# Second layer's projections by pairs of tiles with split operands, and the value bias taken through Wo

### Which function is being tuned?

```python
x = x + attn0(xn) + moe0(xn)                 # layer 0: linear attention, 8 experts, top 2
xn = layernorm(x)                            # stage "d" from here
q = xn @ Wq + bq;  k = xn @ Wk + bk;  v = xn @ Wv + bv
scores = xn @ Wg.T                           # router of layer 1, 8 experts
probs = softmax(q k^T / sqrt(32))            # in blocks of 64 tokens, 8 heads: stage "e"
out = (probs v) @ Wo + bo
x = x + out + moe1(xn)                       # each expert takes its best 512 tokens: stage "f"
```

### What does the change do?

Stage d now goes by 16 units of two tiles. The weights of queries, keys, values and router lie in one tensor and are split once, inside stage c, into a high part (ScalarE) and a low part (VectorE). The transposed activations are split likewise, and every product is three float32r matmuls: 256 columns wide for queries and keys, 264 for values and scores together. Normalisation moves from VectorE to ScalarE, as do the copies of values and scores. The value bias is no longer added to the values: since the rows of `probs` sum to one, it is multiplied once with Wo and added to the output bias. x is stored without bias, and POOL adds the combined bias in stage e. POOL's gathers may run 8 tiles ahead in place of 4. TensorE's and ScalarE's loops in stage d are unrolled.

```diff
+            def bias_of_values():
+                pe.wait_ge(wq1_r, 3)
+                pe.wait_ge(y_sb, ST0)
+                for c in range(DC):
+                    last = pe.matmul(bank[7][:, 0:D], bv1_b[:, c, :], wo1_s[:, c, :], start=c == 0, stop=c == DC - 1)
+                last.then_inc(bo1_ps, 1)
+            def transpose_unit(u):
+                pe.wait_ge(xn_r, NT + 2 * (u + 1))
...
+            def queries_keys(u):
+                pe.wait_ge(xlo_d, u + 1)
+                for b in range(2):
+                    if u >= 1:
+                        pe.wait_ge(qk1_sb, 4 * (u - 1) + 2 * (b + 1))
+                    for j in (2 * b, 2 * b + 1):
+                        k = 0
+                        for c in range(DC):
+                            for w, x in ((wq1_hi, d_hi), (wq1_hi, d_lo), (wq1_lo, d_hi)):
+                                last = pe.matmul(bank[2 + b][:, j % 2 * D:(j % 2 + 1) * D], w[:, c, j * P:(j + 1) * P],
+                                                 x[:, u % 2, c, :], start=k == 0, stop=k == 3 * DC - 1)
+                                k += 1
+                    last.then_inc(qk1_ps, 1)
+            def values_scores(u):
...
+                for i in range(2):
+                    k = 0
+                    for c in range(DC):
+                        for x, w in ((d_hi, wq1_hi), (d_lo, wq1_hi), (d_hi, wq1_lo)):
+                            last = pe.matmul(bank[4 + u % 2 * 2 + i][:, 0:D + E], x[:, u % 2, c, i * P:(i + 1) * P],
+                                             w[:, c, 2 * D:3 * D + E], start=k == 0, stop=k == 3 * DC - 1)
...
+            for u in range(NU + 1):
+                if u < NU:
+                    transpose_unit(u)
+                if u >= 1:
+                    queries_keys(u - 1)
+                    values_scores(u - 1)
@@ scalar: splitting the weights in stage c, and stage d
+                if t == 20:
+                    act.wait_ge(consts_b, 16 * 9)
+                    act.activation(wq1_hi[:, :, :], wqkv1_s[:, :, :], ACT.Copy).then_inc(wq1_r, 1)
...
+            for u in range(NU + 2):
+                if 1 <= u < NU + 1:
+                    high_xT(u - 1)
+                if u < NU:
+                    root_unit(u)
+                    normal_unit(u)
+                if u >= 2:
+                    keep_queries_keys(u - 2)
+                    keep_values_scores(u - 2)
@@ vector
+                if t == 22:
+                    dve.wait_ge(wq1_r, 1)
+                    dve.tensor_tensor(wq1_lo[:, :, :], wqkv1_s[:, :, :], wq1_hi[:, :, :].bitcast(F32), ALU.subtract)\
+                       .then_inc(wq1_r, 1)
+                    dve.tensor_copy(bv1_b[:, :, :], over_last(bv1_c[:, :], P)).then_inc(wq1_r, 1)
...
+            def low_xT(u):
+                dve.wait_ge(aT_sb, NT + u + 1)
+                if u >= 2:
+                    dve.wait_ge(vs_ps, u - 1)
+                dve.tensor_tensor(d_lo[:, u % 2, :, :], bank[u % 2][:, :].rearrange("p (c n) -> p c n", c=DC),
+                                  d_hi[:, u % 2, :, :].bitcast(F32), ALU.subtract).then_inc(xlo_d, 1)
+            dve.wait_ge(bo1_ps, 1)
+            dve.tensor_tensor(bo1_s[:, :], bo1_s[:, :], bank[7][:, 0:D], ALU.add).then_inc(bo1_ps, 1)
+            for u in range(NU + 1):
+                if u < NU:
+                    combine(u, 0)
+                    combine(u, 1)
+                    moments_unit(u)
+                    scale_unit(u)
+                if u >= 1:
+                    low_xT(u - 1)
@@ pool, stage d: the gathers alone
-            for t in range(XB - 1):
+            for t in range(NT):
                 gather_y(t)
-            for t in range(NT):
-                if t + XB - 1 < NT:
-                    gather_y(t + XB - 1)
-                elif t + XB - 1 == NT:
-                    clear_v(0)
-                pool.wait_ge(x1_r, t + 1)
-                if t >= 2:
-                    pool.wait_ge(sd.xb_out[t % 2], 16 * (t // 2))
-                pool.tensor_tensor(d_xb[:, t % 2, :], d_x[:, t % XB, :], bo1_s[:, :], ALU.add).then_inc(sd.xb, 1)
+            clear_v(0)
@@ pool, stage e
             def add_x(s):
+                pool.wait_ge(xbl[s.par], 16 * (s.half + 1))
+                pool.tensor_tensor(e_xb[:, s.par, :], e_xb[:, s.par, :], bo1_s[:, :], ALU.add).then_inc(bo1_r, 1)
+                pool.wait_ge(bo1_r, s.t + 1)
                 pool.wait_ge(y1_sb, s.t + 1)
-                pool.wait_ge(xbl[s.par], 16 * (s.half + 1))
                 pool.tensor_tensor(e_y[:, s.t % 4, :], e_y[:, s.t % 4, :], e_xb[:, s.par, :], ALU.add).then_inc(fin_r, 1)
```

More of the change, by code:

```diff
@@ L92, in two_layers @@
     x1_d = nc.dram_tensor("x_layer1", [N, D], F32).ap()
-    xb1_d = nc.dram_tensor("x1_plus_bias", [N, D], F32).ap()
+    xc1_d = nc.dram_tensor("x1_complete", [N, D], F32).ap()
     def rows(dram, t, lo=0, hi=D):
@@ L114, in sem2 @@
             return [sem(name + "_even"), sem(name + "_odd")]
-        wqkv0_s = sb("wqkv0_s", [P, DC, KVR + D])
         wo0_s = sb("wo0_s", [P, DC, D])
-        wqkv1_s = sb("wqkv1_s", [P, DC, 3 * D])
         wo1_s = sb("wo1_s", [P, DC, D])
-        wg1_s = sb("wg1_s", [P, DC, E])
         bq0_s = sb("bq0_s", [P, DC])
         bqk1_s = sb("bqk1_s", [P, 2 * DC])
-        bv1_s = sb("bv1_s", [P, D])
+        bv1_c = sb("bv1_c", [P, DC])
+        bv1_b = sb("bv1_b", [P, DC, P])
         bo0_s = sb("bo0_s", [P, D])
@@ L136, in two_layers @@
         bit_i = sb("bit_i", [P, NT + 1], I32)
+        wqkv0_s, wq1_hi = sb_twice("wqkv0", [P, DC, KVR + D])
+        wqkv1_s, wq1_lo = sb_twice("wqkv1", [P, DC, 3 * D + E])
         r1, r1s = sb_twice("r1", [P, E, 2 * DC * H])
@@ L284, in two_layers @@
         a_x = work([XP, 2, D])
-        class S:
-            def __init__(self, first):
-                self.first = first
         x_in = [sem(f"x_loaded_{i}") for i in range(XP)]
@@ L308, in two_layers @@
         x1_out, x1_late = [sem(f"x1_stored_{i}") for i in range(4)], sem("last_x1_stored")
[L309 to L312, removed]
+        xn1_out, x1c_out = sem2("xn1_stored"), sem2("complete_x1_stored")
         XB = 4
@@ L350, in two_layers @@
         y_out = [sem(f"y_stored_{i}") for i in range(XB)]
[L355 to L365, removed]
+        NU, DB = NT // 2, 4
+        d_x = work([DB, 2, D], reset=True)
+        d_st, d_mv = work([2, 2, 6]), work([2, 2, 2])
+        d_sd, d_rs, d_nm = work([2, 2]), work([2, 2]), work([2, 2])
+        d_y = [r3f[:, o:o + 4 * TOPK * D].rearrange("p (b k n) -> p b k n", b=4, k=TOPK) for o in (0, N)]
+        d_xn = rt[:, 3 * L // 2:3 * L // 2 + 4 * D].rearrange("p (b i n) -> p b i n", b=2, i=2)
+        d_hi, d_lo = (rts[:, o:o + 4 * D].rearrange("p (b c n) -> p b c n", b=2, c=DC)
+                      for o in (3 * L // 2 + 4 * D, 3 * L // 2 + 8 * D))
+        dy_in = [sem(f"expert_rows_gathered_{i}") for i in range(4)]
         x1_r = sem("x1_complete")
-        qk1_ps, qk1_sb, v1_ps, v1_sb = sem("qk1_in_psum"), sem("qk1_ready"), sem("v1_in_psum"), sem("v1_ready")
-        sc_ps, sc_sb, sc_kept = sem("scores_in_psum"), sem("scores_ready"), sem("scores_kept")
+        qk1_ps, qk1_sb, vs_ps, v1_sb = sem("qk1_in_psum"), sem("qk1_ready"), sem("values_scores_in_psum"), sem("v1_ready")
+        xlo_d, sc_kept = sem("xT_low_ready"), sem("scores_kept")
+        wq1_r, bo1_r, bo1_ps = sem("wqkv1_split"), sem("bias_added_to_x1"), sem("bias_of_values_in_psum")
         NP = NH1 // 2
@@ L491, in _ @@
                 load_w1_0(e)
-            for dst, src in ((wqkv1_s[:, :, :], wqkv1.rearrange("(c p) n -> p c n", p=P)),
+            for dst, src in ((wqkv1_s[:, :, 0:3 * D], wqkv1.rearrange("(c p) n -> p c n", p=P)),
                              (wo1_s[:, :, :], wo1.rearrange("(c p) n -> p c n", p=P)),
-                             (wg1_s[:, :, :], wg1.rearrange("(c p) n -> p c n", p=P)),
+                             (wqkv1_s[:, :, 3 * D:3 * D + E], wg1.rearrange("(c p) n -> p c n", p=P)),
                              (bqk1_s[:, :], bqk1[:, :]),
-                             (bv1_s[:, :], bv1.partition_broadcast(P)),
                              (bo1_s[:, :], bo1.partition_broadcast(P))):
                 sp.dma_start(dst, src).then_inc(consts_b, 16)
+            bv1_v = bv1.rearrange("(h c g d) -> h g d c", h=2, c=DC, g=2)
+            for h in range(2):
+                for g in range(2):
+                    o = 64 * g + 32 * h
+                    with nc.allow_non_contiguous_dma(reason="64 words of a bias, once"):
+                        sp.dma_start(bv1_c[o:o + 32, :], bv1_v[h, g]).then_inc(consts_b, 16)
             def load_rows(t):
@@ L562, in _, with load_x1, store_unit @@
             assert stored == NE
-            def load_x1(t):
-                sp.dma_start(d_x[:, t % XB, :], rows(x1_d, t)).then_inc(xg_in[t % XB], 16)
+            def load_x1(u):
+                if u >= DB:
+                    sp.wait_ge(xn_r, NT + 2 * (u - DB + 1))
+                    sp.wait_ge(x1c_out[u % 2], 16 * ((u - DB) // 2 + 1))
```

(178 more changed lines are left out.)

11 lines of the change are left out of this document (removed).

### What did one profiled run look like?

How to read it: one execution, slowest core, us unless ns; L and a number is a source line. 1 busy time by engine, 2 the same in 40 slices (tenths; PEclk the granted TensorE clock), 3 DMA queues, 4 the chain that set the end, 5 groups by cost and what they waited for, 6 DMA issues and landing times.

```text
span 840.8 us, 20005 instructions
## 1 busy us (share of the span) xinstructions
PE 775.2 (92%) x6524; PEld 689.6 (82%) x6524; DVE 581.4 (69%) x1423; ACT 385.9 (46%) x912; POOL 438.5 (52%) x553
## 2 busy tenths in 40 slices
PE   6998999999999999999889999798888789999993
PEld 5786854999999999999779999676667567888883
DVE  5767776666666666677578777699999565667751
ACT  5424435544444444444335445444555464455430
POOL 3666684234344434499388886111256352666335
PEclk9999999999999999999989999789999898999997
DMA  8668332333333343354466665234456554666324
GB/s 275 212 225 295 127 125 62 87 113 123 112 120 120 108 123 121 108 164 127 122 190 195 189 199 172 61 84 102 108 110 155 143 174 147 148 137 143 64 26 50
DMA packets 140477, 114.92 MB, mean 137 GB/s; under 512 B 49762, under 2 KB 130658, under 8 KB 140388
## 3 DMA queue, kind: packets, MB, share of 16 engines
q1 hardware_dynamic: 127524, 87.94, 35.2%
q0 software_dynamic: 12288, 25.31, 13.2%
q10 hardware_dynamic: 576, 0.52, 0.2%
HBM read 68.77 MB, written 40.76 MB: 130 GB/s over the span
## 4 chain that ended last, share of the span: by engine, by line
PE 68%; DVE 10%; issue 6%; POOL 1%; ACT 1%; POOLq 0%; DVEq 0%; ACTq 0%
PE bank L832 15%; PE banks L850 12%; PE bank L1057 10%; PE bank L890 7%; PE banks L1073 4%; PE banks L760 2%; PE banks L771 2%; DVE rw L1673 2%; PE bank L819 2%; PE bank L899 2%; PE banks L899 2%; DVE rw L1677 1%; PE bank L967 1%; PE banks L905 1%; POOL out_x L2060 1%
## 5 line engine op out<-in xcount | busy, mean ns | idle before, releaser
L832 PE MATMUL bank<-rw,rt 128*128 128x128 f32 x1136 | 138.6, 275 | 0.9 <-ACT rw L1161 0.6
L832 PEld LDWEIGHTS bank<-rw,rt 128*128 128x128 f32 x1136 | 132.5, 192 | 1.8 <-issue 1.3
L850 PE MATMUL banks<-r_split,rt_split 128*128 x852 | 118.8, 289 | 0.1
L1967 POOL TENSOR_TENSOR rw<-r,rw 128x128 f32<-128x128 f32 x64 | 42.0, 656 | 135.2 <-DMA rw<-in_sin_q 135.2
L850 PEld LDWEIGHTS banks<-r_split,rt_split 128*128 128x128 f32 x852 | 106.1, 190 | 0.3 <-issue 0.3
L1057 PE MATMUL bank<-r_split 128*128 128x512 f32 x384 | 91.8, 399 | 4.7 <-issue 4.5
L1955 POOL DMA_INDIRECT rows_by_expert<-rw,slots x64 | 67.6, 1056 | 44.2 <-DVE slots L1478 28.0
L1057 PEld LDWEIGHTS bank<-r_split 128*128 128x128 f32 x384 | 73.5, 193 | 20.4 <-issue 5.1
L1587 DVE TENSOR_TENSOR rt_split<-rw,rt_split 128x512 fp32r<-128x512 f32 x71 | 54.6, 769 | 49.6 <-ACT rt_split L1212 49.6
L1581 DVE TENSOR_TENSOR rw<-rw 128x512 f32<-128x512 f32 x71 | 52.4, 738 | 42.7 <-ACT rw L1206 42.4
L2060 POOL DMA_INDIRECT out_x<-r,idx x32 | 50.3, 1573 | 60.1 <-DVE r L1853 52.4
(11 more groups left out here) (252 smaller groups left out, 1654.6 us busy)
## 6 DMA issues: line engine op xcount, KB each, us to landing
rw<-rows_by_expert SPq DMA_DIRECT2D x71, 128.0 KB
results_by_slot<-rw SPq DMA_DIRECT2D x71, 128.0 KB, 2.1
r<-in_w SPq DMA_DIRECT2D x16, 512.0 KB
rt<-in_w SPq DMA_DIRECT2D x8, 1024.0 KB
rw<-in_x SPq DMA_DIRECT2D x16, 256.0 KB
rw<-in_sin_q SPq DMA_DIRECT2D x32, 128.0 KB
rw<-x_layer SPq DMA_DIRECT2D x32, 128.0 KB
rows_layer<-rw SPq DMA_DIRECT2D x32, 128.0 KB
```

The costliest lines, as they stand in the source:

```text
L832: last = pe.matmul(bank[1 + t % 2][:, k * P:(k + 1) * P], c_w1[:, t % 2, c, k * P:(k + 1) * P], c_xT[:, t % 2, c, :], start=c == 0, stop=c ...
L850: last = pe.matmul(bank[6 + t % 2][:, 0:D], h[:, t % XB, c, :], w[:, ds(e2, 1), o + c * D:o + (c + 1) * D], start=n == 0, stop=n == 3 * HC ...
```

### How fast was the old version?

| | |
|---|---|
| measured, median of 3 runs | 846.0 us (844.72 to 846.41) |
| profiled execution | 842.68 us, span 840.8 us |
| TensorE (PE) busy over the span | 775.2 us, 92% |
| VectorE (DVE) | 581.4 us, 69% |
| ScalarE (ACT) | 385.9 us, 46% |
| POOL | 438.5 us, 52% |
| 440 to 530 us (stage d): PE, DVE, ACT, POOL busy | 89.14, 71.08, 45.21, 70.29 of 90 us |
| the same stretch: granted clock, DMA share | 1.00, 0.65 |
| 550 to 672 us (stage e): PE, DVE, ACT, POOL busy | 102.90, 108.17, 63.42, 42.69 of 122 us |

### What did the forecast say?

It took TensorE to bound the second layer's projections, at 6.7 us per pair of tiles. 846 less 20 saved there plus 3 for the last pair and weight splitting gave 829 us, 8 times in 10 between 822 and 838.

### What happened to the run time?

The kernel now needs 2.4% more time.

The changed kernel takes 866.15 us (862.85 to 871.84, 10 runs) where the kernel before takes 845.66 us (839.95 to 851.49, 10 runs): ratio 1.0237, interval 1.0198 to 1.0275. It is 2.4% slower; 829 us had been forecast. The profiled execution took 865.55 us, its span 863.8 us.

A forecast was written before the change was run, and what follows sets the result against it.

The forecast's parts named there:

- TensorE's work per pair falls from 6.7 to 5.1 us: Second layer's projections: 36 split matmuls at 4.3 us plus four transposes at 0.8 give 5.1 us per pair, not 6.7.
- POOL needs 5.1 us per pair for four gathers once the addition is out of its way: Second layer's projections: four gathers of 1.27 us each take 5.1 us per pair without the 0.74 us addition per tile.
- The engines settle at 5.4 us per pair, 20 us saved: Second layer's projections: TensorE and POOL equally loaded give 5.4 us per pair; 1.3 us saved 16 times, 20 us.
- The last pair gives back 2 us, splitting the weights in the expert stage costs 1 us: Coarser last pair, working after its last gather, costs about 2 us; weight splitting beside the experts perhaps 1 us.
- The second addition in block attention hides in POOL's idle time: Block attention: POOL's new addition, 0.73 us per tile, fits into 77.6 us of idle time and costs about nothing.
- The way to the other side: the addition doesn't hide and gathers wait on transfers, 850 us: Block attention's addition returns 23 us, gathers waiting on transfers shrink the gain: about 850 us; slower overall had 0.04.

The follow-up runs named there:

- run 8: Not a run label: the words say that POOL's gathers may run 8 tiles ahead in place of 4 in the changed kernel, which takes 866.15 us.
- the old kernel's control: Kernel before, without POOL's bias additions and output bias, x stored as is, gathers per consumed tile, at most four tiles ahead: 857.57 us, median of four runs.

### Why was the prediction wrong?

The main cause of the slowdown is the order in which POOL issues its gathers. The kernel before ran them in pairs with a bias addition of 0.74 us behind each pair; the change took the additions away and let the gathers run 8 tiles ahead, so they went out in unbroken trains of 8 to 32, one every 1.30 us. During the first train two of TensorE's signals reached ScalarE 11.5 and 23.4 us after the matmuls that gave them had ended (ScalarE's longest wait was 13.3 us), and for some 8 us TensorE started a matmul only every 1.5 to 2.1 us. Putting one useless addition behind each pair of gathers brought the changed kernel from 866.2 to 848.3 us and left no late signal; replacing the gathers by plain loads (which fetch other tokens' rows) brought it to 820.3 us; grouping the gathers of the old kernel into trains (with its POOL additions left out) made that one 891.6 us, against 847.3 to 863.1 us with the same edits and the gathers mostly in pairs.

Point by point:

- **TensorE's work per pair falls from 6.7 to 5.1 us.** Right, and cautious: it is 4.71 us at the end of the stage, behind the last train, and all through the stage with plain loads. (16 pairs of 6.7 us are 107 us, not the 106 given; nothing rests on it.)
- **POOL needs 5.1 us per pair for four gathers once the addition is out of its way.** The step that failed. The size was right (1.30 us each, 5.2 us per pair), but the addition was read as load alone. It was also the pause between gathers. In stage d the kernel before had only one train, of 8 gathers, while TensorE and ScalarE mostly stood idle. But its trace had a sign elsewhere: in the first stage POOL writes rows by indirect transfers, up to 8 in a row, one every 1.29 us, and four times ScalarE waited 5.1 to 6.9 us for a signal of TensorE's transposes. One of them:

```profile
71.48 0.60 PE L681 MATMUL bank<-ident,rw 128*128 128x128 f32 x4
71.58 1.51 POOL L1955 DMA_INDIRECT rows_by_expert<-rw,slots  x1 [0.30 <-issue]
73.39 0.98 POOL L1955 DMA_INDIRECT rows_by_expert<-rw,slots  x1 [0.30 <-issue]
74.68 0.99 POOL L1955 DMA_INDIRECT rows_by_expert<-rw,slots  x1 [0.30 <-issue]
...
76.83 0.60 ACT L1131 ACTIVATE r<-bank 128x512 f32<-128x512 f32 x1 [6.90 <-remote]
```

The transposes ended at 72.09 us and the signal came at 76.75, 4.7 us late. The DMA engines were full there as well (share 1.00 from 70 to 77 us), so these rows alone don't name the trains as the cause; with them the risk could have been priced.

- **The engines settle at 5.4 us per pair, 20 us saved.** It was about 7.7 us per pair (first pair's matmuls at 435.7 us, last pair's at 551.4, 15 pairs). The 26 us that the cheaper work is worth show only with plain loads, where the stage takes 98.9 us in place of 124.9. As those loads also free POOL of its 5.2 us per pair, part of the 46 us between 866.2 and 820.3 us may be POOL's own pace and not the stall.
- **The last pair gives back 2 us, splitting the weights in the expert stage costs 1 us.** The expert stage took 266.2 us before and after: nothing. The last pair isn't visible, since gathers had run far ahead and the last was issued at 522.6 us, 34 us before the stage ended.
- **The second addition in block attention hides in POOL's idle time.** Nearly right. POOL's idle time ahead of the old addition fell from 77.6 to 48.7 us, and the stage took 142.3 us before and 144.5 after. Over all traces it is 142.5 to 145.3 us in the five kernels with the addition and 140.8 to 142.3 in the three without: 2 us on average.
- **The way to the other side: the addition doesn't hide and gathers wait on transfers, 850 us.** Not what happened. The DMA engines weren't short of room: their share was 0.34 in the worst stall, and at 0.75, with plain loads, nothing stalled.

Two other readings fell as well. With the loops of TensorE and ScalarE rolled up again the kernel stayed at 865.9 us, so the unrolled code isn't the cause. And limiting the gathers to 4 tiles ahead gave only 858.0 us, because trains of up to 24 gathers still formed: a bound on how far they run ahead isn't a bound on how densely they go out.

What lies beneath is open. The runs show that how densely the gathers go out decides it, not which unit inside the chip is overrun. The Trainium skill, "SBUF — State Buffer", section "SBUF: two separate sides", describes another quarrel, in which VectorE's operations keep POOL from writing descriptors; here the gathers keep their length (1017 ns, 1045 before), and in the worst stall, from 450 to 460 us, VectorE ran nothing at all, so it isn't that one. The Trainium skill, "NOTIFIC — the notification-queue block", section 7.1 ("Overflow: three behaviours, one of which stalls the engine"), says that the block which writes the trace records can push back on the engines that feed it. The traces have gaps just there: from 440 to 460 us the trace of the changed kernel holds 36 records of signals, that of the kernel before 179, with the useless addition 244, with plain loads 576. The record is thin wherever gathers run, and thinnest in the stall. Every time in this study comes from a run whose clock was recorded as well, so no run here tells a push-back by the recording from signals that are late by themselves. If the recording takes part, some or all of the slowdown would be gone in a run that records nothing; that wasn't tried.

### What carries over to other kernels?

Before taking a small operation off POOL, see what stands between its indirect gathers: here 0.7 us of other work after each two kept the other engines going (848.3 us), and without it they lost more than the work had cost (866.2 us). When gathers can run far ahead, pace them (with useful work behind each pair, or with plain loads where rows lie in order) rather than only bounding how many are outstanding. In a trace, look for waits ended by something "remote" or "unknown" on a one-core kernel, and for matmuls of one group that start microseconds apart, and then at what POOL does in that stretch. The first stage is such a place in all eight traces here: one line of ScalarE's copies waits 25 to 35 us in all for late signals there, while POOL issues indirect writes in trains. What that costs wasn't measured.

### What did the hardware show that was not expected?

- In trains of gathers of 128 rows of 1 KB, one per 1.30 us, the other engines waited up to 13.3 us for TensorE's signals, and the latest signal came 23.4 us after its matmul. Behind four gathers within 6 us, with one pause of 0.69 us, VectorE still waited 2.0 us. In pairs with 0.92 us or more from the end of one pair to the start of the next (the kernel before, and the changed one with the useless addition), no wait for a late signal showed; in the old kernel's control some pauses were down to 0.75 us from 450 to 485 us and none showed either.
- The lateness isn't about bytes: plain loads moved 229 GB/s over the stage without a stall; in the worst stall it was 98 GB/s.
- A stall is paid twice: the granted clock was 0.50 when TensorE resumed at 451 us. What that clock costs shows at the start of the stage, where the 24 query and key matmuls of a pair took 5.13 us (435.8 us, clock 0.50), against 2.83 us at full clock.
